# One projection moved, the last h turned in another PSUM bank, and a new order for the end of TensorE's queue in a two-layer gated block

**Profiler page.** The page is one execution under the profiler, slowest core; times in us unless marked ns, Lnnn a source line. Parts: engine busy times, 40 slices in busy tenths (PEclk is TensorE's granted clock), DMA queues, the critical chain, the costliest instruction groups (busy, mean ns, idle before and its releaser), DMA issues.

```text
span 135.6 us, 2220 instructions
## 1 busy us (share of the span) xinstructions
PE 115.7 (85%) x729; PEld 76.4 (56%) x739; DVE 112.8 (83%) x265; ACT 90.6 (67%) x188; POOL 34.9 (26%) x79
## 2 busy tenths in 40 slices
PE   5958799960999799999987999999997768899991
PEld 5846674410523356477653676766666546677680
DVE  5999999998995979999986896938898897882970
ACT  2487789039584877685775777895975555864962
POOL 7917100006000000000134712019537432620000
PEclk9999999997557999999999999999999999999999
DMA  4999970000000000000000000000000000000035
GB/s 122 272 346 352 381 214 2 0 0 0 0 0 0 0 5 2 0 0 0 0 0 5 2 0 0 0 5 0 0 2 0 5 0 2 0 2 0 5 116 193
DMA packets 7110, 6.90 MB, mean 51 GB/s; under 512 B 1336, under 2 KB 6842, under 8 KB 7098
## 3 DMA queue, kind: packets, MB, share of 16 engines
q1 hardware_dynamic: 7088, 6.75, 15.7%
q10 hardware_dynamic: 10, 0.00, 0.0%
HBM read 5.70 MB, written 1.05 MB: 50 GB/s over the span
## 4 chain that ended last, share of the span: by engine, by line
PE 52%; DVE 16%; ACT 14%; DMA 7%; SPq 5%; issue 5%; DVEq 0%
PE ps L850 8%; PE ps L851 7%; DMA wgu_raw<-in_L_ffn_w_gate_up_dram 7%; PE ps L909 5%; DVE xs L1216 4%; PE ps L883 4%; PE ps L1103 4%; DVE stats L1127 3%; PE ps L770 3%; PE ps L772 3%; ACT xn L521 2%; PE ps L815 2%; ACT wT L527 2%; PE ps L752 2%; PE ps L841 2%
## 5 line engine op out<-in xcount | busy, mean ns | idle before, releaser
L850 PE MATMUL ps<-wT,xhi 128*128 128x512 bf16 x60 | 23.8, 396 | 1.3 <-ACT xlo L544 1.0
L851 PE MATMUL ps<-wT,xlo 128*128 128x512 bf16 x60 | 23.4, 390 | 0.2
L909 PE MATMUL ps<-wT,wgu_raw 128*128 128x256 bf16 x128 | 16.6, 273 | 0.1
L417 POOL TENSOR_SCALAR ve<-mv 128x2 f32<-128x2 f32 (+2 forms) x10 | 2.5, 246 | 52.8 <-DVE mv L1133 52.8
L909 PEld LDWEIGHTS ps<-wT,wgu_raw 128*128 128x128 f16 x128 | 12.4, 98 | 1.6 <-DVE wgu_raw L1283 0.3
L1127 DVE BATCH_NORM_STATS2 stats<-xs 128x6 f32<-128x256 f32 x32 | 12.3, 413 | 1.1 <-DMA xs<-in_x_dram 0.8
L585 ACT ACTIVATE wgu_raw<-ps 128x512 f16<-128x512 f32 x16 | 9.5, 595 | 4.5 <-PE ps L883 4.0
L533 ACT ACTIVATE wscale<-ps 128x1024 bf16<-128x1024 f32 x6 | 6.1, 1023 | 8.4 <-PE ps L772 8.4
L850 PEld LDWEIGHTS ps<-wT,xhi 128*128 128x128 f16 x64 | 6.4, 100 | 7.7 <-ACT xlo L544 1.5
L851 PEld LDWEIGHTS ps<-wT,xlo 128*128 128x128 f16 x64 | 6.5, 101 | 7.3 <-issue 1.1
L883 PE MATMUL ps<-ident,hbuf 128*128 128x128 f32 x64 | 9.7, 275 | 0.9 <-DVE wgu_raw L1283 0.9
(11 more groups left out here) (172 smaller groups left out, 282.8 us busy)
## 6 DMA issues: line engine op xcount, KB each, us to landing
wgu_raw<-in_L_ffn_w_gate_up_dram SPq DMA_DIRECT2D x4, 512.0 KB, 8.9
ctx_sb<-in_ctx_dram SPq DMA_DIRECT2D x2, 512.0 KB, 7.4
wp_raw<-in_L_ffn_w_proj_dram SPq DMA_DIRECT2D x1, 1024.0 KB, 10.1
out_dram<-xs SPq DMA_DIRECT2D x3, 256.0 KB, 2.1
xs<-in_x_dram SPq DMA_DIRECT2D x2, 256.0 KB, 3.0
xs<-in_x_dram SPq DMA_DIRECT2D x1, 512.0 KB, 6.9
wlin_raw<-in_L_ffn_weight_dram SPq DMA_DIRECT2D x1, 256.0 KB, 9.0
out_dram<-xs SPq DMA_DIRECT2D x2, 128.0 KB, 1.9
```

Of the source, the lines that this page charges most:

```text
L850: pe.matmul(ps[:, bank, :], xhi[:, h, c, o:o + P], w, start=(c == 0), stop=False)
L851: mm = pe.matmul(ps[:, bank, :], xlo[:, h, c, o:o + P], w, start=False, stop=(c == CH - 1))
L909: mm = pe.matmul(proj_at(i), part[:, n % 2, j * P:(j + 1) * P], wT[:, GU_PAIRS + f, j * C:(j + 1) * C], start=(first and f == 0 and j == 0 ...
```

**Starting point.**

| what | value |
|---|---|
| median of three runs | 138.73 us |
| profiled execution: its own time / its span | 137.42 us / 135.6 us |
| busy PE / DVE / ACT / POOL | 115.7 / 112.8 / 90.6 / 34.9 us |
| mean granted TensorE clock over the span | 0.962 of full speed |
| chain that ended last, by engine | PE 52%, DVE 16%, ACT 14%, DMA 7% |
| `h_back` of unit 7, start on PE (timeline) | 74.53 us |
| `project` of unit 6: its start, and the next PE matmul's | 74.96 us, 75.84 us |
| VectorE finished `h` of unit 15 | 102.53 + 0.75 us |
| `square` of unit 15 on ACT | 103.32 + 0.63 us, then its read 103.85 + 0.19 us |
| `amax1` on DVE | 121.93 + 0.16 us |
| first `xq` block ready on DVE, second block ready | 126.00 + 0.42 us, 127.17 + 0.69 us |
| PE's products of blocks 1 to 4, in the chain: start, length | 127.92 us, 4.81 us without a gap |
| last copy out of PSUM begins (chain) | 132.75 us |

**Task.**

```python
def _L0_ffn_ref(x, w_gate_up, w_proj):
    wq_gu = ternary_quant(w_gate_up)
    gu = jnp.einsum('bsd,hd->bsh', x, wq_gu)
    gate, up = jnp.split(gu, 2, axis=-1)
    h = jax.nn.silu(gate) * up
    hn = rms_norm(h)
    wq_p = ternary_quant(w_proj)
    return jnp.einsum('bsh,dh->bsd', hn, wq_p)

def _L1_ffn_ref(x, weight, weight_scale, bias):
    scale = jnp.maximum(jnp.max(jnp.abs(x)) / FP8_MAX, SCALE_EPS)
    x_q = (x / scale).astype(jnp.float8_e4m3fn).astype(jnp.float32)
    w = weight * weight_scale
    out = jnp.einsum('bsi,oi->bso', x_q, w) + bias
    return out

x = x + jnp.tanh(g_xattn[0]) * _L0_xattn_ref(16, 64, 256, w, u, _layernorm(x), ctx_2048)
x = x + jnp.tanh(g_ffn[0]) * _L0_ffn_ref(_layernorm(x), w_gate_up, w_proj)
x = x + jnp.tanh(g_xattn[1]) * _L1_xattn_ref(_layernorm(x), ctx_2048, mask)   # masked softmax attention
x = x + jnp.tanh(g_ffn[1]) * _L1_ffn_ref(_layernorm(x), weight, weight_scale, bias)
```

**Modification.**

`project` of unit 6 is issued ahead of gate 8 and no longer behind `h_back` of unit 7. `h_back` of unit 15 writes bank 1, not bank 3, and doesn't wait for the low half of unit 14. At the end, the residual of block 2 goes ahead of the turn of tile group 2, the spread of the maximum goes ahead of the last turn, the six dummy matmuls before it are gone and four at the end become two, and the residual of block 4 (tile 7, one tile) is put in its bank behind the products of block 1.

```diff
-WARM_LAST = 6
-WARM_TURN = 4
+WARM_TURN = 2
+        def turned(n):
+            return ps[:, 1 if n == UNITS - 1 else 3, :]
             def h_high(n):
                 act.wait_ge(hT_ps, n + 1)
-                act.activation(hhi[:, n % 2, :], ps[:, 3, :], ACT.Copy).then_inc(hhi_ready, 1)
+                act.activation(hhi[:, n % 2, :], turned(n), ACT.Copy).then_inc(hhi_ready, 1)
             def h_back(n):
                 pe.wait_ge(h_ready, n + 1)
-                if n >= 1:
+                if 1 <= n < UNITS - 1:
                     pe.wait_ge(hlo_ready, n)
                 for j in range(4):
-                    t = pe.matmul(ps[:, 3, j * P:(j + 1) * P], hbuf[:, n % 2, j * P:(j + 1) * P], ident[:, :],
+                    t = pe.matmul(turned(n)[:, j * P:(j + 1) * P], hbuf[:, n % 2, j * P:(j + 1) * P], ident[:, :],
                                   start=(j == 0), stop=False, is_transpose=True, skip_group_check=True)
@@ residual_back
                 if k == 0:
                     pe.wait_ge(bias_ready, 1)
-                    pe.wait_ge(h_ready, UNITS)
-                if k == 2:
                     pe.wait_ge(hlo_ready, UNITS)
@@ the loop over the units
             for n in range(UNITS + 2):
+                if n == 2 * TPC:
+                    project(n - 2)
                 if n < UNITS:
                     gate(n)
                     up(n)
...
-                if n >= 2:
+                if n >= 2 and n != 2 * TPC:
                     project(n - 2)
@@ the end
             channel_major(3, 0, xn3T_ps)
             attend(4)
             channel_major(3, 1, xn3T_ps)
+            residual_back(2)
             channel_major(3, 2, xn3T_ps)
-            residual_back(2)
             channel_major(3, 3, xn3T_ps)
-            keep_warm(WARM_LAST, 7, wT)
+            spread_greatest()
             channel_major(3, 4, xn3T_ps)
-            spread_greatest()
             residual_back(3)
-            residual_back(4)
             keep_warm(WARM_TURN, 4, wT)
...
                 mm.then_inc(lin_ps, 1)
+                if k == 1:
+                    residual_back(4)
@@ vector engine
             def h_low(n):
                 dve.wait_ge(hhi_ready, n + 1)
-                dve.tensor_tensor(hlo[:, n % 2, :], ps[:, 3, :], hhi[:, n % 2, :], ALU.subtract).then_inc(hlo_ready, 1)
+                dve.tensor_tensor(hlo[:, n % 2, :], turned(n), hhi[:, n % 2, :], ALU.subtract).then_inc(hlo_ready, 1)
```

**Estimate beforehand.** Three stretches with different limits: unit 6's low half and ScalarE's high half around gate 8, VectorE's chain after the last h, the spread wait and products at the end. +0.3 - 0.6 - 1.4 + 0.86 = -0.85 us gives 137.9 us, range 137.0 to 138.8.

**Effect.** Change in run time: -1.1%.

The kernel after takes 137.01 us (median of four executions, 136.83 to 137.72) against 138.66 us before; the ratio is 0.989, with a 95% interval of 0.985 to 0.994. Twelve more executions in a later session gave 137.87 us against 138.41 us, ratio 0.996 (0.993 to 0.999). All 16 together have a median of 137.7 us; 84 executions of the kernel before, over the four later sessions, each on another chip, have one of 138.4 us.

A forecast was written before the change was run, and what follows sets the result against it.

The forecast's parts named there:

- the four terms: Whole change: projection +0.3, last h -0.6, spread wait -1.4, residual of block 4 +0.86, sum -0.85 us.
- the new order: At the end: TensorE reaches the spread before the maximum is ready, VectorE's wait shrinks 1.75 to 0.35 us, 1.4 gained.
- The residual of the last block among the products: At the end: products run without a gap, so block 4's residual standing among them loses 0.86 us.
- The last h in another bank: Last turn: starts 0.7 us sooner, VectorE's last low half 0.62 us sooner; VectorE carries the chain, 0.6 us gained.
- The projection ahead of gate 8: Ahead of gate 8: operand ready only at 72.25 us, gate 8 pushed back, left stretch does not close; 0.3 us lost.
- The forecast's worst case: Last products: gaps around block 0 lower the clock, 4.81 us up to doubles, about 141 us; slower by over 0.5%: 0.09.

**Why the prediction came out right.**

The forecast was 137.9 us, 0.85 us faster, with 137.0 to 138.8 us as the range. The measured 137.01 us is 1.65 us faster and lies inside the range by 0.01 us. The direction and the size of each of the four terms held, and so did their sum for what the edits do. The other 0.9 us of the measured gain was not foreseen and, as far as the traces show, comes from no edit.

The main cause of the measured gain, as far as the edits made it: six dummy matmuls no longer stand between the maximum and its spread. From `amax1` to the scale 2.41 us became 1.15 us. The forecast was 1.4 us for this term, as VectorE's wait for the spread was to shrink from 1.75 to 0.35 us; it shrank to 0.48 us, and the term measured 1.26. The forecast gave the credit to the new order, in which TensorE reaches the spread early, and did not name the dummies. That reason did not hold: with nothing but the ten dummies of the end taken out of the kernel before, in the old order, the same 1.15 us stood there, the last residual stayed off the products' path, and the kernel took 137.34 us against 138.35 in the same session.

- The residual of the last block among the products. Forecast 0.86 us lost, measured 9.23 - 8.41 = 0.82 us between the scale and the last copy. Put back ahead of block 0, where TensorE had 0.43 us of dummies and 0.40 us of waiting, it cost nothing (8.40 us; 136.25 us in all).
- The last h in another bank. Forecast 0.6 us gained. The gap between the last two low halves fell from 2.12 to 1.46 us, and nothing behind it gave any back: `amax1`, the maximum per partition, stayed 16.6 us behind the last of them in all kernels. With that edit alone the kernel took 137.54 us against 138.58.
- The projection ahead of gate 8. Forecast 0.3 us lost, measured 0.38 us. Filling a wait of 0.96 us looks like a gain, but the projection's operand came only in the middle of it, so gate 8 was pushed back. The work it left behind had stood in another wait, that for the high half of unit 7. The chain gate 8, up 8, turn, high half, subtraction is rigid and now starts later. The proof is a pair of edits. With the subtraction of unit 7 put behind gate 9, so that gate 9 fills the hole, the stretch became 0.50 us shorter than in the kernel before. With that second edit and the projection in its old place it did not change (25.88 and 25.87 us).
- The clock at the end. The forecast's worst case was that gaps of 0.4 and 0.8 us around block 0 bring the lower level. The gaps were 0.40 and 0.53 us, the granted clock of the last 13 us was 1.00, and the last 30 products took 3.44 us, 0.115 us each, against 42 in 4.81 us, 0.115 us each, in the kernel before.

The four terms add up to 0.38 - 0.66 - 1.26 + 0.82 = -0.72 us, and the traces show 55.42 - 54.69 = 0.73 us. The first median is 0.9 us beyond that. The edits don't reach the front, the part ahead of VectorE's clearing of E, the buffer of the attention weights, at about 77 us. The moved projection starts at 72.5 us, but VectorE's own queue sets that clearing: from its fourth h on, at about 54 us, 23.71 us passed to it before and 23.70 us after. In the front TensorE's clock fell to 0.50 of full speed between 29 and 33 us in every kept trace without a filled front, and came back 7 to 14 us later (6.75 us at a mean clock of 0.975, as (1 - 0.975) x 135 x 2, and twice that at 0.95). Executions of one and the same kernel, the one before, took 138.8 us at a mean clock of 0.95, 137.9 us at 0.962 and 137.6 us at 0.975. Three of the first four executions of the kernel after had 0.975 and none of its next twelve, which gave 137.87 us against 138.41, 0.54 us faster. At equal clock the change is worth 0.5 to 0.7 us.

That the missing 0.9 us lie in the front is inferred, as only one execution of that session has a trace. Three things speak for it. In all 14 kept traces (one execution each of the two kernels, of a repeat and of eleven variants) the distances behind the clearing of E repeat to 0.03 us where no edit acts, and only the front moves, by 2.8 us. The two kept executions of the kernels before and after differ by 0.54 us, which is the 0.73 us of the edits less 0.19 us of front; the 137.42 us of the one before are 1.2 us below its session's median. And the kernels with a filled front, whose clock mostly stayed up, took 1.5 and 1.9 us less than without. Why the first session met the short stretch three times out of four was not found: in the later sessions 5 of 84 executions of the kernel before had it, and its four of the first session have no clock on record. Not all of the front's variation is the clock, either: executions of one class differ by up to 1.6 us, and in the traces VectorE's work on a later part of x, which a DMA brings, starts anywhere from 9.23 to 10.21 us.

The Trainium skill says in "TensorE: Matmul & The Clock Gate", section "What's actually happening", that TensorE's clock follows how busy it has been lately and that the point of change depends on a phase which the kernel doesn't set. The traces agree with the first half: the clock fell near 31.4 us after TensorE had worked 2.19 of 3.3 us, and did not fall where dummies had made that 3.05 us. The second would explain executions of different length of one kernel, and no run here isolates it.

The best version has the residual of the last block ahead of the products, the subtraction of unit 7 behind gate 9 and 16 dummies in the front. It took 134.29 us against 138.35 us, 2.9% less than the kernel before, and 2.6% less than the kernel after in its second session (137.87 us, on another chip).

**What to carry to other kernels.**

Moving work into a wait gains only if the place it leaves closes: look at what stands behind it, and whether that waits for another engine by a chain that now starts later. Price matmuls that nobody reads like any other work where something urgent stands behind them in the engine's queue, and use real work that is due anyway to fill the gap. When a change is smaller than the spread of the whole execution, measure it by distances between marks inside the trace, which repeated here to 0.03 us, and compare executions at equal clock.

**What the runs showed of the hardware.**

Dummies cost 1.26 us at the end and saved time in the front. The same kind of matmul, 16 of them in TensorE's idle stretches between 28 and 34 us, kept the clock at its upper level there and took the best version from 135.75 to 134.29 us and the kernel after from 137.87 to 136.00 us (each pair from two sessions, between which the kernel before moved by 0.06 and 0.25 us). At the end, single gaps of 0.40 and 0.53 us between stretches of work left the clock at 1.00. In the front it fell to 0.50 near 31.4 us although no single wait in the 7 us before was longer than 1.11 us.

The low level cost less than TensorE could lose by it. A mean clock of 0.95 instead of 0.975 over a span of 135 us is 0.025 x 135 x 2 = 6.75 us more at half speed, in which TensorE loses at most 3.4 us of full-speed work. The medians of the kernel before differ by 1.2 us between these classes (138.77 and 137.61 us), about a third of that. That the rest ran beside other engines' work or fell into waits is an argument; no run separates the two.
